# Second mixture and recurrent scan of a two-layer model: a new order, other engines for the expert products, an f32 down product

**Profile.** The page is one execution under the profiler, slowest core; times in us unless marked ns, Lnnn a source line. Parts: engine busy times, 40 slices in busy tenths (PEclk is TensorE's granted clock), DMA queues, the critical chain, the costliest instruction groups (busy, mean ns, idle before and its releaser), DMA issues.

```text
span 543.6 us, 9140 instructions
## 1 busy us (share of the span) xinstructions
PE 382.1 (70%) x3252; PEld 263.9 (49%) x3252; DVE 357.7 (66%) x886; ACT 197.4 (36%) x397; POOL 238.4 (44%) x215
## 2 busy tenths in 40 slices
PE   1369898999968693128999999910176585585687
PEld 1246676777746562014666666600033453453545
DVE  5987975877768646985333333327779779769753
ACT  4015444544543462102333333310035245255252
POOL 5878676858781923556794220047051040010000
PEclk9979999999998986557999999975568788788799
DMA  6688455566371001511442221021001000000000
GB/s 229 212 257 259 143 177 176 175 195 210 109 242 43 21 1 58 182 32 42 124 145 69 60 59 51 30 77 52 5 11 30 1 19 1 1 20 1 1 20 20
DMA packets 39675, 48.40 MB, mean 89 GB/s; under 512 B 3056, under 2 KB 31600, under 8 KB 39632
## 3 DMA queue, kind: packets, MB, share of 16 engines
q1 hardware_dynamic: 37760, 42.70, 24.6%
q0 software_dynamic: 1872, 5.11, 3.5%
HBM read 34.31 MB, written 13.50 MB: 88 GB/s over the span
## 4 chain that ended last, share of the span: by engine, by line
PE 40%; DVE 32%; issue 11%; DMA 8%; POOL 4%; ACT 3%; SPq 1%; POOLq 0%; DVEq 0%; ACTq 0%
DVE nmx L961 4%; PE dve_b L1444 3%; PE act_b L1499 2%; PE act_b L1501 2%; DMA stack_rows<-misc 2%; PE dve_b L1473 2%; PE act_b L1444 2%; DMA region<-stack_rows 2%; PE act_b L1518 2%; DVE we L1312 2%; PE turn_b L1444 2%; DVE work L943 2%; DVE we L1364 2%; PE act_b L1730 2%; PE act_b L1731 2%
## 5 line engine op out<-in xcount | busy, mean ns | idle before, releaser
L961 DVE TENSOR_REDUCE nmx<-dve_b 128x2 bf16<-128x512 f32 (+1 forms) x96 | 59.9, 678 | 5.6 <-PE dve_b L1474 5.3
L664 POOL TENSOR_TENSOR krstd<-kvar,const 128x2 f32<-128x2 f32 x8 | 5.7, 707 | 118.4 <-DVE kvar L1325 103.9
L719 ACT ACTIVATE probs<-act_b 128x512 f32<-128x512 f32 x96 | 50.7, 602 | 10.0 <-PE act_b L1503 10.0
L552 POOL TENSOR_TENSOR we<-stage,we 128x1024 f16<-128x1024 f32 x24 | 53.1, 2214 | 2.0
L1473 PE MATMUL dve_b<-region 128*128 128x128 f16 (+1 forms) x256 | 38.0, 258 | 14.1 <-DMA region<-stack_rows 11.4
L641 POOL DMA_INDIRECT vcols<-token_rows,index x23 | 23.4, 1016 | 44.0 <-PE turn_b L1696 23.2
L1230 DVE TENSOR_TENSOR probs<-turn_b,probs 128x512 f16<-128x512 f32 x23 | 15.9, 692 | 36.6 <-ACT probs L825 36.6
L1501 PE MATMUL act_b<-nmR,pick 128*128 128x256 bf16 (+1 forms) x256 | 38.2, 253 | 0.0
L1499 PE MATMUL act_b<-region 128*128 128x256 f16 (+1 forms) x128 | 37.7, 335 | 0.4 <-ACT probs L719 0.4
L1226 DVE SCALAR_TENSOR_TENSOR probs<-dve_b,probs 128x512 f32<-128x512 f32 x23 | 15.9, 691 | 29.6 <-PE dve_b L1711 29.6
L550 POOL TENSOR_SCALAR stage<-stage 128x1024 f32<-128x1024 f32 (+2 forms) x36 | 35.2, 978 | 0.0
(11 more groups left out here) (245 smaller groups left out, 1131.2 us busy)
## 6 DMA issues: line engine op xcount, KB each, us to landing
stage<-in_weights SPq DMA_DIRECT2D x24, 512.0 KB, 4.8
stage<-in_weights SPq DMA_DIRECT2D x11, 384.0 KB, 3.4
stack_rows<-misc SPq DMA_DIRECT2D x8, 512.0 KB, 3.2
stack_rows<-misc SPq DMA_DIRECT2D x16, 256.0 KB, 3.5
region<-stack_rows SPq DMA_DIRECT2D x16, 256.0 KB, 3.2
region<-stack_rows SPq DMA_DIRECT2D x32, 128.0 KB, 3.8
expert_rows<-probs SPq DMA_DIRECT2D x23, 128.0 KB, 2.2
xres<-in_x SPq DMA_DIRECT2D x4, 256.0 KB, 6.1
```

The costliest lines, as they stand in the source:

```text
L552: pool.tensor_tensor(low, s, high, ALU.subtract).then_inc(w_ready, 1)
L719: act.activation(probs[:, k % 6, :], act_b(name)[:], ACT.Exp, scale=SCORE_DOWN).then_inc(act_used.sem, 1)
L961: dve.tensor_reduce(nmx[h][:, t, h0:h0 + nh], dve_b(name)[:].rearrange("p (h n) -> p h n", h=nh), X, ALU.max, negate=True).then_inc(dve_us ...
```

**Old kernel.**

- time before, median of 3: 545.82 us (542.59 to 549.43)
- the profiled execution: 545.43 us, span 543.6 us
- busy: PE, DVE, ACT, POOL: 382.1, 357.7, 197.4, 238.4 us
- second layer, 398 to 437 us: PE, DVE, ACT, POOL busy: 28.11, 33.22, 16.05, 9.77 us of 39.00
- 437 to 474 us: the same: 23.87, 30.82, 17.81, 5.16 us of 37.00
- granted TensorE clock in these two stretches: 0.76 and 0.85 of full speed
- 511 to 543.6 us (end): the same four: 24.39, 17.86, 12.00, 0.69 us of 32.60, clock 1.00

**Computes.**

```python
# scan over 256 steps, per batch and feature; k = layernorm(x), v = ctx
def step(carry, kv_t):
    p, q, o = carry
    kt, vt = kv_t
    no = jnp.maximum(o, u + kt)
    A = jnp.exp(o - no)
    E = jnp.exp(u + kt - no)
    y = (A * p + E * vt) / (A * q + E)
    no2 = jnp.maximum(w + o, kt)
    A2 = jnp.exp(w + o - no2)
    E2 = jnp.exp(kt - no2)
    return ((A2 * p + E2 * vt, A2 * q + E2, no2), y)
...
# second mixture: 8 experts of 128 hidden units, the best 2 of each token, and a shared one
scores = jax.nn.sigmoid(xf @ gate_w.T)
top_scores, sel_idx = jax.lax.top_k(scores, TOP_K)
for k in range(TOP_K):
    xs = xf * top_scores[:, k][:, None]
    h1 = jnp.einsum('td,ehd->teh', xs, w1)
    h3 = jnp.einsum('td,ehd->teh', xs, w3)
    h = jax.nn.silu(h1) * h3
    routed = routed + jnp.einsum('teh,te,edh->td', h, onehot, w2)
shared = jax.nn.silu(xf @ ws1.T) * (xf @ ws3.T) @ ws2.T
...
x = x + _L1_xattn_ref(4, 256, 256, L1_xattn_w, L1_xattn_u, _layernorm(x, axis=-1), ctx_2048)
x = x + _L1_ffn_ref(_layernorm(x, axis=-1), ...)
```

**Patch.** The keys of batch c + 1 are normed (on GpSimd), transposed, and brought to their exponents and exponentials in slot c, so slot c begins with the scan itself; each half of the scan has a room of its own in memory. Slots 1 to 3 scale the ups on ScalarE instead of multiplying on VectorE, and GpSimd multiplies them with the gates; the last slot keeps the product on VectorE. The down product takes f32 operands in one product per expert, and its weights are loaded as f32, without a split. The order of the six chunks on TensorE changes, down products follow their chunk, four banks serve gates, ups and transposes, and four buffers hold the gates' results instead of two. `CHUNKS1` is unchanged. Renames of rings are left out below, as are the two sums of the scan's numerator and denominator, which become one instruction of twice the size.

```diff
...
+def gate_order(b):
+
+    order = ["g00", "u00", "g01", "u01", "g02", "u02", "00", "g10", "u10", "01", "g11", "u11", "02", "10", "g12", "u12", "11", "12"]
+    return [f"m{n[:-2]}{b}{n[-2:]}" for n in order if n[0] != "u" or b < BATCH - 1]
...
+        w2 = region[:, 2 * W2:].bitcast(F32)
         w_at = {"a": wa, "e": we, "b": wb}
         stage = [sb(f"stage{s}", [P, E0]) for s in range(STAGES)]
...
+        class Chunk:
+
+
+            def __init__(self, c):
+                a = wf[c]
+                self.ex = a[:, 0:2048].rearrange("p (k s n) -> p k s n", k=4, s=2)
+                self.onew = self.ex[:, 0, 0]
+                self.omax = a[:, 2048:2305]
+                self.pq = a[:, 2305:2819].rearrange("p (k n) -> p k n", k=2)
+                self.nd = self.pq[:, :, 0:TOK]
+                self.y = self.nd[:, 0]
...
+                self.h1 = a[:, 2820:5124].rearrange("p (t n) -> p t n", t=TT)
+                self.m = a[:, 5124:7428].rearrange("p (t e n) -> p t e n", t=TT, e=NE1)
...
+        chunks = [Chunk(c) for c in range(DC)]
         backs = [Back(b) for b in range(BATCH)]
-        sgC = wf[0][:, 10500:11524].rearrange("p (k n) -> p k n", k=2)
+        SG = 4
+        sgC = [wf[i % 2][:, 11012 + 512 * (i // 2):11524 + 512 * (i // 2)] for i in range(SG)]
...
         turn_b, act_b, dve_b = (ring(n, depth, e) for (n, depth), e in zip((("turn_b", 2), ("act_b", 3), ("dve_b", 3)), ring_events()))
+        back_turn, back_act, back_one, back_last = (
+            Ring(banks, sem(n + "_filled"), sem(n + "_used"), e) for n, banks, e in zip(
+                ("back_turn", "back_act", "back_one", "back_last"),
+                (turn_b.banks, act_b.banks + dve_b.banks[2:], dve_b.banks[:1], turn_b.banks), back_events()))
+        mix_b = dve_b.banks[1]
...
+                if k == 0:
+                    sp.dma_start(w2, w_d[:, FIRST_COL["b"] + W2:FIRST_COL["b"] + B_COLS]).then_inc(w2_loaded, 16)
...
+            def key_values(b):
+
+                pool.wait_ge(back_rstd.sem, back_rstd.at(f"ln3{b}"))
+                for t in range(TT):
+                    ins = pool.tensor_scalar(backs[b].kx[:, t, :], backs[b].x[:, t, :], kmv[:, 0, t, 0:1], krstd[:, 0, t:t + 1], ALU.subtract, ALU.mult)
+                ins.then_inc(key_rows.sem, 1)
+
+            def back_product(b, t, c):
+
+                e0, n = CHUNKS1[c]
+                i = 6 * b + 3 * t + c
+                name = f"mu{b}{t}{c}"
+                pool.wait_ge(back_act.used.sem, back_act.used.at(name))
+                h = backs[b].h1[:, t, e0 * P:(e0 + n) * P]
+                pool.tensor_tensor(h, h, sgC[i % SG][:, 0:n * P], ALU.mult).then_inc(back_hid.sem, 1)
+
             gather_results(0)
             gather_results(1)
-            for b in batches:
-                back_root(f"ln3{b}")
-                if b + 1 < BATCH:
-                    third_rows(b + 1)
-                if b + 2 < BATCH:
-                    gather_results(b + 2)
-                back_root(f"ln4{b}")
+            back_root("ln30")
+            for c in batches:
+                old, nxt = c - 1, c + 1
+                mix = c > 0
+                if nxt < BATCH:
+                    third_rows(nxt)
+                if mix:
+                    for i in range(3):
+                        back_product(old, 0, i)
+                if nxt < BATCH:
+                    back_root(f"ln3{nxt}")
+                    key_values(nxt)
+                if mix:
+                    back_product(old, 1, 0)
+                    back_product(old, 1, 1)
+                if nxt + 1 < BATCH:
+                    gather_results(nxt + 1)
+                if mix:
+                    back_product(old, 1, 2)
+                back_root(f"ln4{c}")
...
             def wkv_exponentials(b, c):
-                ex = backs[b].ex
+                ex = chunks[c].ex[:, :, 1, :]
                 act.wait_ge(wkv_in.sem, wkv_in.at(f"{b}{c}"))
-                act.activation(ex[:], ex[:], ACT.Exp).then_inc(wkv_exp.sem, 1)
+                act.wait_ge(back_turn.used.sem, back_turn.used.at(f"kT{b}{c}"))
+                act.activation(ex, ex, ACT.Exp).then_inc(wkv_exp.sem, 1)
...
+                i = 6 * b + 3 * t + c
+                act.wait_ge(back_act.filled.sem, back_act.filled.at(name))
+                if i >= SG:
+                    b_, t_, c_ = (i - SG) // 6, (i - SG) % 6 // 3, (i - SG) % 3
+                    if b_ < BATCH - 1:
+                        act.wait_ge(back_hid.sem, back_hid.at(f"{b_}{t_}{c_}"))
+                    else:
+                        act.wait_ge(back_last.used.sem, back_last.used.at(f"mu{b_}{t_}{c_}"))
+                if t == 0 and c == 0:
                     act.wait_ge(scores_ready.sem, scores_ready.at(b))
...
+            def back_up(b, t, c):
+
+                e0, n = CHUNKS1[c]
+                name = f"mu{b}{t}{c}"
+                act.wait_ge(back_act.filled.sem, back_act.filled.at(name))
+                if t == 0 and c == 0:
+                    act.wait_ge(chosen_scores.sem, chosen_scores.at(b))
+                for e in range(e0, e0 + n):
+                    s = sm[:, t, e:e + 1] if e < EXPERTS else PROD_DOWN
+                    r = slice((e - e0) * P, (e - e0 + 1) * P)
+                    ins = act.activation(backs[b].h1[:, t, e * P:(e + 1) * P], back_act(name)[:, r], ACT.Copy, scale=s)
+                ins.then_inc(back_act.used.sem, 1)
...
 
             def back_turned(b):
-                act.wait_ge(turn_filled.sem, turn_filled.at(f"x4{b}"))
-                act.activation(backs[b].x4T[:, 0], turn_b(f"x4{b}")[:].rearrange("p (c n) -> p c n", c=DC), ACT.Copy, scale=A_UP).then_inc(back_highs.sem, 1)
-
+                act.wait_ge(back_turn.filled.sem, back_turn.filled.at(f"x4{b}"))
+                act.activation(backs[b].x4T[:, 0], back_turn(f"x4{b}")[:].rearrange("p (c n) -> p c n", c=DC), ACT.Copy, scale=A_UP).then_inc(back_high.sem, 1)
+
+            for c in range(DC):
+                wkv_exponentials(0, c)
             for c in range(BATCH + 1):
-                old, new = c - 1, c
+                old, new, nxt = c - 1, c, c + 1
                 if c:
                     back_router(old)
                     back_gate(old, 0, 0)
+                    if old < BATCH - 1:
+                        back_up(old, 0, 0)
                     back_gate(old, 0, 1)
-                if new < BATCH:
-                    wkv_exponentials(new, 0)
-                if c:
+                    if old < BATCH - 1:
+                        back_up(old, 0, 1)
                     back_gate(old, 0, 2)
+                    if old < BATCH - 1:
+                        back_up(old, 0, 2)
+                    back_hidden(old, 0, 0)
                     back_gate(old, 1, 0)
-                    back_hidden(old, 0, 0)
+                    if old < BATCH - 1:
+                        back_up(old, 1, 0)
                     back_hidden(old, 0, 1)
                     back_gate(old, 1, 1)
-                if new < BATCH:
-                    wkv_exponentials(new, 1)
+                    if old < BATCH - 1:
+                        back_up(old, 1, 1)
+                    back_hidden(old, 0, 2)
+                    back_hidden(old, 1, 0)
+                    back_gate(old, 1, 2)
+                    if old < BATCH - 1:
+                        back_up(old, 1, 2)
+                if nxt < BATCH:
+                    wkv_exponentials(nxt, 0)
                 if c:
-                    back_hidden(old, 0, 2)
-                    back_gate(old, 1, 2)
-                    for i in range(3):
-                        back_hidden(old, 1, i)
+                    back_hidden(old, 1, 1)
+                if nxt < BATCH:
+                    wkv_exponentials(nxt, 1)
+                if c:
...
-            def back_up(b, t, c):
+                dve.scalar_tensor_tensor(sm[:], klg[:], PROD_DOWN, hot[:, 0], ALU.mult, ALU.mult).then_inc(chosen_scores.sem, 1)
+
+            def last_up(b, t, c):
+
                 e0, n = CHUNKS1[c]
                 name = f"mu{b}{t}{c}"
-                dve.wait_ge(dve_filled.sem, dve_filled.at(name))
-                dve.wait_ge(act_used.sem, act_used.at(f"mg{b}{t}{c}"))
...
                     r = slice((e - e0) * P, (e - e0 + 1) * P)
-                    ins = dve.scalar_tensor_tensor(backs[b].h1[:, t, e * P:(e + 1) * P], dve_b(name)[:, r], s, sgC[:, (3 * t + c) % 2, r], ALU.mult, ALU.mult)
-                ins.then_inc(dve_used.sem, 1)
-
-            def hidden_halves(b, t, c):
-                e0, n = CHUNKS1[c]
-                name = f"m{b}{t}{c}"
-                m16 = backs[b].m16
-                dve.wait_ge(back_highs.sem, back_highs.at(name))
-                dve.tensor_tensor(m16[:, t, 1, e0:e0 + n, :], turn_b(name)[:, 0:n * P].rearrange("p (e n) -> p e n", e=n),
-                                  m16[:, t, 0, e0:e0 + n, :], ALU.subtract).then_inc(turn_used.sem, 1)
```

(199 more changed lines are left out.)

157 lines of the change are left out of this document (70 added, 87 removed).

**Effect.** Faster: a run takes 4.6% less time than it did.

The kernel after takes 522.38 us (516.92 to 525.05, four runs) against 545.57 us for the kernel before in the same comparison. The ratio is 0.9538, 95% interval 0.9434 to 0.9641.

A forecast was written before the change was run, and what follows sets the result against it. VectorE was taken to pace the second layer, with ScalarE's chain the next limit at 33.5 us per slot. 545.8 - 19.5 + 3 + 1.5 = 530.8, less 2 us in the third slot, gave 529 us; range 516 to 543 us.

The forecast's parts named there:

- 21.5 us in the middle slots: Three second-layer slots holding scan and mixture: 3 x 6.5 = 19.5 us saved, the third 2 us more without next keys.
- VectorE's saving: Each middle slot: VectorE loses products of ups and gates, 5.1 us, low halves, about 3.3 us, norm of keys, 0.7 us.
- some 3 us of waits per slot: Middle slots: VectorE's waits on ScalarE go, with exponentials asked for a slot ahead; VectorE then needs about 28 us.
- ScalarE's chain as the next limit: Middle slots: scores after about 9 us, 18 us of gates, ups and copies, then 5 us of closing work; 32 to 33 us.
- the four per slot of the forecast: Middle slots: ScalarE loses about four table loads of 1.28 us, because both exponentials stand together.
- some stalls: Middle slots: ScalarE's chain stalls at times on GpSimd, which takes 1.3 us for a product of 512 columns.
- beneath ScalarE's chain: Middle slots: TensorE's f32 down products, about 0.4 us each at full clock, fit under ScalarE's chain.
- The first slot, forecast 3 us longer: First slot of the second layer: gets the exponents of batch 1 but hides two exponentials; 3 us longer.
- The last slot, forecast 1.5 us longer: Last slot of the second layer: bound by TensorE, pays for f32 down products; 1.5 us longer.

**Why the prediction was right.**

**The main cause.** The kernel became faster for two reasons of like size: VectorE had less work in the second layer, and the new order took away waits between its pieces. Of the 28.5 us that the slots with a scan lost in sum (the first slot, and the three middle ones that also hold the mixture: 154.6 to 126.1 us), 24.1 us are VectorE's busy time and 4.4 us its idle time. But the work alone does not bring that. With VectorE's products and low halves cut to a few columns in the old order (537.25 us, where the kernel before took 548.18 us), those four slots lost 14.0 us (leaving out 4 us of fills that the test needed), and VectorE waited 4.3 us longer than before, above all for ScalarE. With the new order alone, all work left on its engine (534.46 us), they lost 12.4 us, 9.2 us of them waits. With both (526.08 us) they lost 23.1 us, of the 26.4 us that the two make in sum. VectorE's work set the pace only together with the waits that the old order put between its pieces: keys, exponents, exponentials and scan of one half followed each other in the same slot. The other 5.4 us of the 28.5 all lie in the first slot (39.2 us with order and cut work, 33.7 us after the change), where the change also moves a norm of keys to GpSimd, joins two sums and has an order of its own; no kernel took these apart.

**The forecast time, 529 us: near, in part by luck.** The forecast had the second layer 17.0 us shorter (21.5 us in the middle slots, less 3 in the first and 1.5 in the last); the profiles show 26.8 us. That error of 9.8 us was partly offset by another: the forecast gave the first layer nothing, and the second began 6.4 us later.

**VectorE's saving, forecast as 5.1 + 3.3 + 0.7 = 9.1 us per slot: right.** Its busy time per middle slot went from 33.9, 33.9 and 31.5 us to 24.8, 25.9 and 19.3 us, by 9.2, 7.9 and 12.2 us; the third also has no next keys to prepare. It was forecast that some 3 us of waits per slot would go as well, which left VectorE 28 us with the waits that stay. With the order alone they went in part, 5.6 us over the three middle slots. In the kernel after, their sum is 22 us as before: VectorE waits 6.8 us for the down product (2.5 before), 6.2 us for the roots of the norms on GpSimd (4.7 before) and 4.8 us for the transposes of the quotient (none before).

**ScalarE's chain as the next limit, 32 to 33 us: right in its length, not in what holds it.** The forecast was 33.5 us per slot, 31.5 us for the third; the slots take 31.6, 31.6 and 29.2 us. ScalarE's work was forecast well. Its groups by form over the three slots, before:

```profile
L864 ACT ACTIVATE we<-act_b,s 128x128 f32<-128x128 f32 x48 | 13.6, 390 | 0.5 <-PE act_b L1444 0.5
L864 ACT ACT_TABLE_LOAD x9 | 11.5, 1283 | 6.9 <-DVE s L1349 6.8
L844 ACT ACT_TABLE_LOAD x6 | 7.7, 1283 | 0.1
...
L848 ACT ACT_TABLE_LOAD x3 | 3.8, 1283 | 0.1
```

and after, with the ups (L935) in addition to the gates (L922):

```profile
L922 ACT ACTIVATE we<-act_b,s 128x128 f32<-128x128 f32 x40 | 11.6, 387 | 10.1 <-PE act_b L1512 10.0
L935 ACT ACTIVATE we<-act_b,sm 128x128 f32<-128x128 f32 x28 | 8.1, 391 | 1.1 <-PE act_b L1512 1.1
...
L935 ACT ACTIVATE we<-dve_b,sm 128x128 f32<-128x128 f32 x20 | 5.9, 413 | 0.3 <-PE dve_b L1512 0.3
...
L922 ACT ACT_TABLE_LOAD x3 | 3.8, 1283 | 5.2 <-DVE s L1434 5.2
L900 ACT ACT_TABLE_LOAD x2 | 2.6, 1283 | 0.0
...
L904 ACT ACT_TABLE_LOAD x1 | 1.3, 1283 | 0.0
```

Eighteen table loads became six, 15.4 us less, the four per slot of the forecast, which paid for the ups: ScalarE is busy 49.0 us in these slots, where it was 52.3 us. The Trainium skill, "ScalarE: Activation LUTs", section "What ACT_TABLE_LOAD costs", gives about 1283 ns for one and another 1380 ns for a drain; the trace agrees with the first, 1283 ns. It shows no row of a drain and no time for one: in the kernel before, a load from 424.78 to 426.06 us stands 0.02 us behind the ACTIVATE ahead of it and 0.02 us ahead of the next. But of the chain of work in the three slots, followed back from the mark at a slot's end through what released each step, ScalarE holds only 7.2, 6.4 and 3.7 us. In the first it is GpSimd, with 11.7 us: its products, the norm of the next keys and the gathers, where the forecast had "some stalls"; with its product of ups and gates cut to 8 columns (518.34 us) this slot fell by 2.7 us. In the second and third it is TensorE, with 16.2 and 18.4 us, which the forecast had put beneath ScalarE's chain. With the down product halved (513.64 us) the third fell by 5.0 us. The second fell by 0.6 us, but TensorE's granted clock fell there as well, from 0.95 to 0.83, so what its products are worth in that slot stays open.

**The first slot, forecast 3 us longer: missed, 0.3 us.** It holds 5.1 us more of VectorE's work, but nearly all of its waits for exponentials and transposes are now hidden behind other work of VectorE, so its idle time fell from 9.3 to 4.4 us. With the order alone, and the norms still on VectorE, this slot grew by 5.5 us.

**The last slot, forecast 1.5 us longer: 1.7 us.** A down product of 256 columns is two records of 0.216 us in the chain, about 0.43 us; the forecast was 0.4. It replaces three f16 products, 0.11 us each at full clock. For the 18 products of the slot that is 1.8 us more, an estimate from these records.

**Not foreseen: the first layer, put at nothing.** The load of the f32 down weights goes ahead of a unit that GpSimd must split before it may gather. GpSimd waited 8.92 instead of 5.81 us there, and the block stage took 3.3 us longer on the mean of three profiles against five. No kernel was measured with that load moved, so the cause is argued from the order of events. The start of that stage also came 2.0 us later on the mean, in code that is the same; this stays open.

In sum, with these means in place of the 6.4 us of one pair of profiles: -28.8 + 0.3 + 1.7 + 3.3 + 2.0 = -21.5 us. The medians differ by 23.2 us, and the four executions after by 8 us among themselves, so the sum is as close as they allow.

**What to carry to other kernels.**

When one engine is busy for eight tenths of a stage, taking work from it may bring only part of that work as time, until the order is changed so that no step waits for an answer from another engine that was asked for just before. Price the two apart, since each brought about half here. Look at the stages that the change does not mean to touch: a load put into another place of a queue can hold up the engine that splits what is behind it, as seems to have happened here. Work moved ahead by one slot goes partly into the waits of the slot that receives it: 5.1 us more of VectorE's work made the first slot 0.3 us longer here, but 9.1 us more, with the order alone, 5.5 us. And before a test with less work on TensorE is read, compare the granted clock of the two runs in the same stretch.

**What the runs showed of the hardware.**

GpSimd's products made some of VectorE's instructions longer. In the three middle slots after, the groups of VectorE's scans (lines 1381 and 1382) and of a tiny operation:

```profile
L1382 DVE TENSOR_TENSOR_SCAN we<-we 128x256 f32<-128x256 f32 x6 | 7.1, 1183 | 0.0
L1381 DVE TENSOR_TENSOR_SCAN we<-we 128x256 f32<-128x256 f32 x6 | 6.0, 1007 | 0.2
...
L1409 DVE TENSOR_SCALAR kvar<-kmv 128x2 f32<-128x2 f32 x3 | 2.3, 767 | 0.1
```

With GpSimd's product of ups and gates cut to 8 columns, the same instructions:

```profile
L1381 DVE TENSOR_TENSOR_SCAN we<-we 128x256 f32<-128x256 f32 x6 | 5.1, 850 | 0.2
...
L1382 DVE TENSOR_TENSOR_SCAN we<-we 128x256 f32<-128x256 f32 x6 | 4.0, 664 | 0.0
...
L1409 DVE TENSOR_SCALAR kvar<-kmv 128x2 f32<-128x2 f32 x3 | 0.5, 169 | 0.1
```

VectorE's busy time in these slots fell from 70.0 to 64.5 us though it did the same. The means mix two kinds. Seven of the twelve scans take 0.66 to 0.69 us; the other five, which began while an operation of GpSimd on 512 columns was running, take 1.64 to 1.73 us, as here:

```profile
447.96 2.40 POOL L717 TENSOR_TENSOR we<-we 128x512 f32<-128x512 f32 x2 [0.80 <-ACT we L935]
448.42 1.69 DVE L1382 TENSOR_TENSOR_SCAN we<-we 128x256 f32<-128x256 f32 x1
...
454.04 1.26 POOL L717 TENSOR_TENSOR we<-we 128x512 f32<-128x512 f32 x1
...
454.87 0.68 DVE L1364 TENSOR_TENSOR_SCAN we<-const,turn_b 128x256 f32<-128x256 f32 x1 [0.69 <-issue]
```

The last line is a scan that reads one input from a PSUM bank (turn_b); it began beside such a product and took 0.68 us. The scans of line 1381 keep a mean of 850 ns with the product cut, since one of them stands beside GpSimd's sum of rows. The Trainium skill, "GPSIMD Engine Reference", section "1. Specifications", says that GpSimd shares its SBUF interfaces with VectorE and that they contend when VectorE runs in a 2-port mode or reads two inputs from SBUF. The scans agree, those with two such inputs and the one with an input in PSUM. The tiny operation has one input; no run here shows in which mode it ran. The norm of the keys also costs more where it now is: GpSimd takes 1.46 us for one of 256 columns on the mean of these slots, where VectorE took 0.37 us at its shortest before.
